# Later scaling of token blocks 2 and 3 and a later Gelu table load in a fused attention and feed-forward layer

**Trace summary.** The page is one execution under the profiler, slowest core; times in us unless marked ns, Lnnn a source line. Parts: engine busy times, 40 slices in busy tenths (PEclk is TensorE's granted clock), DMA queues, the critical chain, the costliest instruction groups (busy, mean ns, idle before and its releaser), DMA issues.

```text
span 166.0 us, 2860 instructions
## 1 busy us (share of the span) xinstructions
PE 151.8 (91%) x1097; PEld 110.8 (67%) x1097; DVE 121.8 (73%) x265; ACT 99.0 (60%) x147; POOL 41.3 (25%) x48
## 2 busy tenths in 40 slices
PE   7699999999999999889799978999999899999880
PEld 5599776974788676879655855344444588888650
DVE  0005598896967868873379998889999879689972
ACT  3145345529416296342736669799778579999210
POOL 3900000000000000000003545199999920000002
PEclk9969999999999999999999999999999999999998
DMA  5999999600000000000000000000000000002406
GB/s 133 246 251 409 402 365 397 202 4 0 0 0 4 0 4 0 2 0 0 4 0 2 0 0 4 0 0 0 0 0 4 0 0 4 0 0 100 154 3 253
DMA packets 6284, 12.22 MB, mean 74 GB/s; under 512 B 576, under 2 KB 4032, under 8 KB 6016
## 3 DMA queue, kind: packets, MB, share of 16 engines
q1 hardware_dynamic: 6128, 11.92, 21.7%
q10 hardware_dynamic: 144, 0.13, 0.2%
HBM read 9.95 MB, written 2.10 MB: 73 GB/s over the span
## 4 chain that ended last, share of the span: by engine, by line
PE 58%; ACT 16%; DVE 15%; issue 4%; DMA 3%; POOLq 1%; POOL 1%; SPq 0%; DVEq 0%; ACTq 0%
PE ps L1219 8%; PE ps L1020 8%; PE ps L1213 6%; PE ps L993 6%; ACT scr L628 5%; PE ps L1164 4%; PE ps L1032 4%; DVE arena L946 4%; PE ps L1041 4%; PE ps L1178 3%; DMA arena<-ctx_in_dram 3%; ACT arena L641 3%; PE ps L1081 2%; DVE sm L869 2%; DVE sm L853 2%
## 5 line engine op out<-in xcount | busy, mean ns | idle before, releaser
L1252 PE MATMUL ps<-woutq,arena 128*128 128x256 f16 x256 | 29.0, 273 | 1.3 <-DVE arena L946 1.0
L1252 PEld LDWEIGHTS ps<-woutq,arena 128*128 128x128 f16 x256 | 24.7, 98 | 5.5 <-DVE arena L946 1.5
L946 DVE SCALAR_TENSOR_TENSOR arena<-scr,sm,arena 128x1024 f16<-128x1024 int16 x16 | 19.9, 1277 | 2.9 <-ACT scr L628 2.4
L613 ACT ACTIVATE arena<-ps,colv,sm 128x1024 f32<-128x1024 f32 (+1 forms) x19 | 19.4, 1073 | 3.8 <-PE ps L1219 3.5
L1219 PE MATMUL ps<-arena,winq 128*128 128x512 f16 x64 | 18.2, 380 | 0.3 <-DVE arena L905 0.3
L1213 PE MATMUL ps<-arena,winq 128*128 128x512 f16 x64 | 18.2, 379 | 0.0
L401 POOL TENSOR_TENSOR arena<-scr,arena 128x512 f32<-128x512 f32 x1 | 1.3, 1275 | 64.8 <-ACT scr L582 64.8
L628 ACT ACTIVATE scr<-arena,sm 128x1024 int16<-128x1024 f32 x15 | 16.1, 1134 | 0.0
L1041 PE MATMUL ps<-wvo,arena 128*128 128x256 f32 x64 | 15.8, 388 | 0.0
L417 POOL TENSOR_SCALAR arena<-arena,sm 128x1024 f16<-128x1024 f32 x12 | 15.0, 1272 | 0.1
L921 DVE TENSOR_REDUCE sm<-arena 128x1 f32<-128x1024 f32 x13 | 14.9, 1206 | 0.2 <-ACT arena L613 0.2
(11 more groups left out here) (198 smaller groups left out, 272.3 us busy)
## 6 DMA issues: line engine op xcount, KB each, us to landing
arena<-x_dram SPq DMA_DIRECT2D x4, 512.0 KB, 10.2
arena<-ctx_in_dram SPq DMA_DIRECT2D x4, 448.0 KB, 7.5
out_dram<-arena SPq DMA_DIRECT2D x7, 256.0 KB, 2.0
tabs<-tab_dram SPq DMA_DIRECT2D x1, 1328.5 KB, 15.8
arena<-winT_dram SPq DMA_DIRECT2D x1, 1024.0 KB, 17.4
arena<-turn_dram SPq DMA_DIRECT2D x1, 1024.0 KB, 11.0
arena<-wout_dram SPq DMA_DIRECT2D x1, 1024.0 KB, 12.1
arena<-wqT_dram SPq DMA_DIRECT2D x1, 256.0 KB, 8.8
```

The source lines that it names most:

```text
L613: a.activation(H[:, f, t0:t0 + 512 * count], ps[:, b0:b0 + count, :].rearrange("p n c -> p (n c)"), ACT.Gelu, bias=colv[:, 6 + f:7 + f], s ...
L946: v.scalar_tensor_tensor(out=low_piece(n), in0=n16[:, n % 8, :], scalar=rf[:, f:f + 1], in1=piece(Hhi, n), op0=ALU.mult, op1=ALU.subtract) ...
L1252: last = t.matmul(o[:, 256 * (k % 2):256 * (k % 2) + 256], part[:, f, t0:t0 + 128] if part is Hhi else part[:, f % 4, t0:t0 + 128], woutq[ ...
```

**Timings so far.**

| | before |
|---|---|
| time, median of 3 runs | 170.08 us (168.01 to 170.49) |
| the profiled execution | 168.01 us |
| its span in the profile | 166.0 us |
| granted TensorE clock, mean | 0.986 |
| TensorE matmuls, busy | 151.8 us (91%) |
| VectorE, busy | 121.8 us (73%) |
| ScalarE, busy | 99.0 us (60%) |
| GpSimd, busy | 41.3 us (25%) |
| Gelu groups, ScalarE L613 | 19.4 us, 19 instructions |
| hidden maxima, 128x1024, VectorE L921 | 14.9 us, 13 instructions |
| chain that ended last | PE 58%, ACT 16%, DVE 15% |

**Reference program.**

```python
def quantize_a16(x):                       # one scale for the whole tensor
    scale = 32767.0 / max(abs(x))
    return clip(round(x * scale), -32768, 32767) / scale

x_sim = quantize_a16(layernorm(x))         # 2048 tokens x 256
hidden = gelu(x_sim @ W_in_sim + b_in)     # 2048 x 1024
hidden_sim = quantize_a16(hidden)
out = x + hidden_sim @ W_out_sim + b_out
```

**Modification.** On ScalarE the dummy Gelu, whose table load comes with it, moves from ahead of the wait for the token scale to behind the scaling of block 1. The scaling of block 2 moves from there to behind the Gelu of unit 1, and that of block 3 from behind unit 1 to behind unit 3. On VectorE the low parts of blocks 2 and 3 move in the same way, behind the maxima of units 1 and 3.

```diff
-            a.activation(warm[:, 1:2], one, ACT.Gelu)
             act.wait_ge(S["yq_scale"], 1)
             a.mul(n16[:, 0, 512:1024], yt3[:, 1, 0:512], ysc).then_inc(S["yu_a"], 1)
             y_round(1)
-            y_round(2)
+            a.activation(warm[:, 1:2], one, ACT.Gelu)
             act.wait_ge(S["sc1_ready"], 1)
 ...
             for n in range(PAIRS):
                 gelu(n)
-                if n == 1:
-                    y_round(3)
+                if n in (1, 3):
+                    y_round(2 + n // 2)
 ...
             y_low(1, slice(0, 2))
-            dve.wait_ge(S["yu_a"], 3)
-            dve.wait_ge(S["yhi_p"], 3)
-            y_low(2, slice(0, 2))
             for n in range(PAIRS):
                 dve.wait_ge(S["h_ready"], n + 1)
                 v.tensor_reduce(hm[:, n:n + 1], piece(H, n), AX.X, ALU.max, apply_absolute_value=True)
-                if n == 1:
-                    dve.wait_ge(S["yu_a"], 4)
-                    dve.wait_ge(S["yhi_p"], 4)
-                    y_low(3, slice(0, 2))
+                if n in (1, 3):
+                    c = 2 + n // 2
+                    dve.wait_ge(S["yu_a"], c + 1)
+                    dve.wait_ge(S["yhi_p"], c + 1)
+                    y_low(c, slice(0, 2))
```

**Forecast.** TensorE's hidden-layer matmuls were taken to bound the kernel until the last Gelu and last 512-wide maximum. Terms of -0.2 and +0.3 gave about +0.1 us, so 170.0 us was predicted, range 168.0 to 171.2.

**Outcome.** Slower: a run takes 1.5% more time than it did.

| | before | after |
|---|---|---|
| time, median of 20 runs each | 168.96 us (166.11 to 170.49) | 170.53 us (169.48 to 171.49) |
| ratio | | 1.0147, 95% interval 1.0111 to 1.0184 |
| the profiled execution, its span | 168.01 us, 166.0 us | 170.94 us, 168.9 us |
| granted TensorE clock, mean | 0.986 | 0.985 |
| VectorE hidden maxima 128x1024, busy and idle before | 14.9, 0.2 us | 14.9, 2.0 us |

The change makes the kernel slower by something near 1%. The medians of all 20 runs differ by 1.57 us (0.9%); the ratio is larger because its comparison leaves out runs over 1.5% above the fastest of their kernel, and one run of before at 166.11 us sets that bound low.

What follows compares the result with a forecast made beforehand.

Steps and rivals of the forecast that it cites:

- The forecast sum: Whole kernel: -0.2 us from an earlier first scaling plus 0.3 us from a later last maximum, about +0.1 us.
- the table load fits between the scaling of block 1 and the first Gelu: ScalarE: load behind scalings of blocks 0 and 1, about 105.8 to 107.3 us with dummy Gelu; first Gelu should not move.
- the first scaling starts up to 0.2 us sooner: ScalarE: no longer behind the table load, the scaling brings the first low matmul forward by as much; -0.2 us in sum.
- the low part of block 3 ends 0.2 us too late: VectorE: maxima at 1.13 us and low parts at 2.1 end at 118.0 us; TensorE wants the last at 117.86.
- none if the low parts run alone on their memory port, up to 0.5 if Gelus come late: Range around TensorE's 0.2 us stall for the last low part: none with the port alone, up to 0.5 with late Gelus.
- the last of VectorE's maxima starts 0.3 us late: VectorE's queue end: five 512-wide maxima at 0.65 us end at 131.5 us, the last starting 0.3 us later than before.
- the forecast's nine maxima: VectorE, after the last low part: nine more maxima end at 128.3 us, where the 512-wide ones began at 127.61 us.
- The strongest way to a slower end: ScalarE's Gelu queue, one scaling longer, holds back PSUM banks and low parts several times, 1 us each: about 173.6 us.

Runs made afterwards that it cites:

- the repeat: The changed kernel measured once more with no edit: 169.37 us (10 runs) against 168.83 for the kernel before, ratio 1.0007.

**Why the prediction was wrong: the place of the pause was right, its size was not.**

The main cause of the measured outcome: the change puts VectorE's low part of token block 3 (the last 512 tokens) against a bias addition of GpSimd, behind which it waits, and so it ends 14.69 us behind the mark, when TensorE wants it at 13.86 us. The mark is the start of VectorE's reciprocal of the token scale, the last thing both kernels do alike: at 103.82 us in the trace before, 105.50 us after. TensorE starts those matmuls 0.89 us late, and everything behind moves by as much. A second collision adds 0.32 us: once the largest hidden values are known, VectorE writes them on a 128x128 diagonal, and this small write waits behind a GpSimd instruction. Together 1.2 us from the mark to the end (62.18 us before, 63.40 and 63.41 us in two traces after). With the bias additions moved away and nothing of the change undone, the low part ended at 12.53 us, TensorE did not pause, and the stretch was 62.59 us. With GpSimd also held until the diagonal was written, the write took 0.29 us and the stretch was 61.74 us.

Point by point:

- Forecast: no measurable change, 170.0 us, range 168.0 to 171.2, and 0.93 for a change within 2%. The time, 170.53 us, lies in the range and within 2%, but the ratio to the kernel before was 1.0147 with an interval of 1.0111 to 1.0184, which excludes no change. The forecast sum was +0.1 us, and the traces show +1.2. That the absolute time fell near 170.0 us owes something to chance: it started from a median of three runs, 170.08 us, where 20 runs gave 168.96.
- Forecast: the table load fits between the scaling of block 1 and the first Gelu. Right. It ran from 107.47 to 108.75 us, the Gelu started at 109.70, and with the load alone put back the stretch was 63.44 us, against 63.40.
- Forecast: the first scaling starts up to 0.2 us sooner, and the first low matmul with it. The scaling did start 0.2 us sooner behind the mark (0.19 against 0.39 us), but the matmul waits for VectorE, which was busy with its own half of block 0: the run of 15 low matmuls starts 2.30 us behind the mark in both traces. The term was 0, not -0.2.
- Forecast: the low part of block 3 ends 0.2 us too late, by a sum in which each low part takes 2.1 us. **This is the step that failed.** The place of the pause was right; its size was 0.89 us. 2.1 us was taken as a length, from a low part that happened to wait 1 us: it was issued at 108.51 us, and GpSimd was busy until 109.53. It is a wait, to the end of the GpSimd instruction under way, and then 1.1 us. Measured were 2.60 us for block 2 and 2.21 us for block 3 in the change, and for block 3 3.33 us when it stood one unit earlier and 1.27 us one unit later. The longer low part of block 2 moved that of block 3 on, so it ended 0.5 us later than forecast; TensorE also wanted it 0.16 us earlier than was read from the chain, where a piece begins only at the end of the one before (117.70 us in the timeline, 117.86 in the chain); and 0.06 us pass between the low part and the matmul.
- Forecast: "none if the low parts run alone on their memory port, up to 0.5 if Gelus come late". The first holds: with the bias additions moved, that of block 3 met an idle GpSimd, took 1.27 us, and TensorE did not pause; that of block 2 took 1.38 us, with 0.3 us of a GpSimd instruction left when it was issued. The first Gelu was on time in the change.
- Forecast: the last of VectorE's maxima starts 0.3 us late, as the last link of its queue. It started 0.88 us late, 28.29 against 27.41 us behind the mark, and for another reason: it waited for the last Gelu, which TensorE's pause had made late. The queue was late as well, the first 512-wide maximum by 0.96 us, but had caught up. The two do not add; the larger counts. (By its own terms the forecast's nine maxima end at 128.2 us, not 128.3.)
- Not in the sum: the write of the diagonal, 0.70 us before and 1.02 us after, against 0.29 us with GpSimd held back. It ended 0.09 us behind the end of one of GpSimd's last instructions, so its length depends on how much of such an instruction is left when it is issued.
- The strongest way to a slower end was put as Gelus that keep banks back, 173.6 us. No trace shows TensorE waiting for a Gelu in the hidden layer.

The rest of the 2.9 us between the two traces, 1.68 us, lies ahead of the mark and is no fixed cost of the changed code: the mark came at 105.50 and at 104.29 us in two traces of the changed kernel. Eight float32 matmuls near 20 us account for it, with 1.70 us. The chain before, and after:

```profile
19.12 3.54 PE ps L1020 x8
```

```profile
19.10 5.24 PE ps L1017 x8
```

Windows of TensorE, before and then after: us, busy time, instructions, granted clock, DMA share, GB/s.

```profile
8.00:12.00 4.00, 4.00 (x24) 0.62 1.05 234
20.00:24.00 4.00, 4.00 (x21) 1.00 1.00 373
```

```profile
8.00:12.00 4.00, 4.00 (x29) 1.00 1.07 275
20.00:24.00 4.00, 4.00 (x7) 0.57 1.02 364
```

In both, the clock is at its lower level, 1.2 GHz, for between 3 and 4 us. At 8 to 12 us that left no trace in the time: the matmuls behind this stretch started at 15.11 us, and at 15.08 us in the trace whose clock had not fallen there. At 20 us it cost 1.7 us. The second trace of the changed kernel had its fall at 8 to 12 us; its mark is 0.47 us later than before because its first float32 matmuls waited longer for their data and started at 6.71 us instead of 6.14.

Runs of one kernel differ by 2 to 4 us, against the 1.2 us of the change; 20 runs gave a loss of 1.57 us between medians and 10 others 0.54. How much of this spread the clock makes is not shown: in the repeat, three runs of the changed kernel with a mean granted clock of 1.0 took 167.57, 170.62 and 171.16 us. What stays open is the exact end-to-end loss: the traces support 1.2 us. The changed kernel showed both places of the fall; whether the program shifts their odds was not tested, and of the kernel before there is one trace.

**What to carry to other kernels.**

When VectorE work with two SBUF inputs is moved in time, do not move its measured duration with it. Lay GpSimd's instructions beside it, and take the end of the one running as the start of the work. A long instruction of GpSimd then makes a barrier: here the low part ended 14.70 or 14.69 us behind the mark, whether it was issued at the start or in the middle of the addition. The cheaper fix is often to move GpSimd's work that nobody waits for, as the bias additions here, and to keep short VectorE instructions of a serial chain clear of it. Where the noise of the runs is as large as the effect, measure from the last instruction that both programs share to the end; that stretch repeated within the 0.05 us of its reading, where two medians of the same kernel lay 1.2 us apart.

**What the runs showed of the hardware that was not expected.**

- A VectorE write of 128x128 float32 with one tensor and scalars as its inputs is held up in the same way: 0.49 to 1.13 us with GpSimd busy, 0.29 us with GpSimd held.
- In the changed kernel's trace the granted clock was at its lower level, 1.2 GHz, from about 20.4 to 23.8 us, with no wait of TensorE since 5.8 us; from 16.8 to 19 us its work was 20 matmuls of one column each. The trace of before has the same work there and no fall. Its own fall, from 7.6 to 11.1 us, came behind a wait of 1.7 us for input data that ended at 6.14 us.
- In the trace with GpSimd held at the diagonal, the clock did not fall ahead of the last microsecond (mean 0.998), and yet the first 64 float32 matmuls took 10.44 us against 9.13 us before. No run here explains that.
